# Fourth convolution in bf16, its side taps in four 64x64 quarters, images 1 and 3 with swapped column parity

## What was changed

- The fourth convolution's image moves from `img` (fp32r) to a buffer of its own in bf16, `img3`, which POOL clears after the all-reduce; VectorE waits for that ahead of `round_inner`.
- Its weights move to `w3` (bf16), and a copy with its two halves of partitions exchanged, `w3x`, is made by two transfers on SP's queue.
- The third convolution writes images 1 and 3 with their halves of partitions exchanged (odd columns in partitions 0 to 63). Its weights move to `w2`, 192 columns wide, so that columns 64 to 191 are the same weights with the output halves exchanged. The fourth convolution reads images 1 and 3 with `w3x`, and its output is in the usual order again.
- The side taps of the fourth convolution become matmuls of 64 x 64. With one image of either order four of them use the four quarters of the array, and each image's two write different partitions of its bank, so there is no wait for a swap (`side_taps3`).
- `inner_normalisation` moves ahead of the first convolution's statistics.

The number of matmuls stays: 12 main and 16 side matmuls.

```diff
-        wq = sb("wq", [4, 6, 128], F32R)
+        wq = sb("wq", [2, 6, 128], F32R)
+        w2 = sb("w2", [5, 192], F32R)
+        w3 = sb("w3", [3, 192], BF16)
+        w3x = sb("w3x", [3, 192], BF16)
+        img3 = sb("img3", [NB, PAD], BF16)
...
+            sp.wait_ge(wq_ready[3], 4)
+            for half in range(2):
+                sp.dma_start(w3x[64 * half:64 * half + 64], w3[64 - 64 * half:128 - 64 * half]).then_inc(w3x_in, 16)
...
+            def main_weights(k, b, kh):
+                if k < 2:
+                    return wq[:, k, kh, :]
+                if k == 2:
+                    return w2[:, kh, 64 * (b % 2):64 * (b % 2) + 128]
+                return (w3, w3x)[b % 2][:, kh, 0:128]
...
+            def side_taps3(even, odd, begin=(), stop=()):
+                top, low = slice(0, 64), slice(64, 128)
+                pe.wait_ge(w3x_in, 32)
+                for a in range(2):
+                    for to_even in (True, False):
+                        for b in (even, odd):
+                            q = low if to_even == (b == even) else top
+                            o = top if to_even else low
+                            last = mm(ps[o, BANKS[1][b], :], (w3, w3x)[b % 2][q, a, 128:192],
+                                      image3(b, a + 1, -1, q) if to_even else image3(b, a, 1, q),
+                                      start=b in begin and a == 0, stop=b in stop and a == 1)
+                            if a == 1 and not to_even and b in stop:
+                                last.then_inc(conv_done[3], 1)
...
-            pe.wait_ge(wq_ready[3], 7)
-            convolve(3, 0)
-            convolve(3, 1)
-            side_taps(3, 0, 1)
-            swap_images()
-            side_taps(3, 1, 0, stop=True)
-            convolve(3, 2)
+            pe.wait_ge(wq_ready[3], 4)
+            pe.wait_ge(img3_zero, 1)
+            main_taps(3, 0, 0)
+            main_taps(3, 1, 0)
+            side_taps3(0, 1, stop=(0, 1))
+            main_taps(3, 2, 0)
             arrived(3, 3, 0)
-            side_taps(3, 2, 3, begin=True)
-            swap_images()
-            side_taps(3, 3, 2, stops=(2,))
-            swap_image()
+            side_taps3(2, 3, begin=(3,), stop=(2,))
             main_taps(3, 3, 0, begin=False, stop=True)
...
+                if k == 3:
+                    out(w3[:, :, 0:128], taps)
+                    out(w3[:, 0:2, 128:192], sides)
+                    dve.wait_ge(wq_ready[3], 2)
+                    zero(w3[0:64, 0, 64:128])
+                    zero(w3[64:128, 2, 0:64])
+                    return
+                out(w2[:, 0:3, 0:128], taps)
+                out(w2[:, 0:3, 128:192], taps[:, :, 0:64])
+                out(w2[0:64, 3:5, 64:128], sides[0:64])
+                out(w2[64:128, 3:5, 0:64], sides[64:128])
+                out(w2[64:128, 3:5, 128:192], sides[64:128])
...
-            for b in range(NB - 1):
+            inner_normalisation()
+            for b in range(NB):
                 link_stats(0, b)
-            link_stats(0, 3)
...
             tanh_weights(2)
             tanh_weights(3)
-            inner_normalisation()
...
-                V.tensor_scalar(image(0, b), as_rows(q_in[:, b % 2, :]), LEVELS, None, ALU.min).then_inc(q_ready, 1)
+                V.tensor_scalar(image3(b), as_rows(q_in[:, b % 2, :]), LEVELS, None, ALU.min).then_inc(q_ready, 1)
...
             G.memset(wq[:].bitcast(F32), 0.0).then_inc(wq_zero, 1)
-            pool.wait_ge(wq_zero, 1)
+            G.memset(w2[:].bitcast(F32), 0.0).then_inc(wq_zero, 1)
+            G.memset(w3[:], 0.0).then_inc(wq_zero, 1)
+            pool.wait_ge(wq_zero, 3)
...
             G.partition_all_reduce(wmax_all[:], wmax[:], 128, bass.bass_isa.ReduceOp.max).then_inc(wmax_done, 1)
             pool.wait_ge(wmax_done, 1)
+            G.memset(img3[:], 0.0).then_inc(img3_zero, 1)
+            pool.wait_ge(img3_zero, 1)
             pool.wait_ge(pv_done, NB * JT)
             G.memset(hblk[:], 0.0).then_inc(hblk_zero, 1)
```

More of the change, by code:

```diff
@@ L216, in image, with image3 @@
             return img[q, part, b, first:first + H * PITCH].rearrange("q (r s) -> q r s", s=PITCH)[:, :, 0:S2]
+        def image3(b, kh=1, ds=0, q=slice(0, 128)):
+            first = 1 + PITCH * kh + ds
+            return img3[q, b, first:first + H * PITCH].rearrange("q (r s) -> q r s", s=PITCH)[:, :, 0:S2]
         def head(p):
@@ L236, in build @@
         conv_done = sems("conv_done", 4)
-        wq_ready = sems("wq_ready", 4)
+        wq_ready, w3x_in, img3_zero = sems("wq_ready", 4), sem("w3x_in"), sem("img3_zero")
         wq_zero, borders_zero, hblk_zero = (sem(n) for n in ("wq_zero", "borders_zero", "hblk_zero"))
@@ L399, in arrived, with side_weights @@
                     pe.wait_ge((hi_done, lo_done)[part], NB * k + b + 1)
+            def main_weights(k, b, kh):
[4 more added lines that the diff above has]
+                return (w3, w3x)[b % 2][:, kh, 0:128]
+            def side_weights(k, b, q, a):
+                if k < 2:
+                    return wq[q, k, 3 + a, :]
+                return w2[q, 3 + a, 64 * (b % 2):64 * (b % 2) + 128]
             def main_taps(k, b, part, begin=True, stop=False):
                 arrived(k, b, part)
+                if k == 3 and b % 2:
+                    pe.wait_ge(w3x_in, 32)
                 for kh in range(3):
-                    last = mm(ps[:, BANKS[k % 2][b], :], wq[:, k, kh, :], image(part, b, kh),
+                    last = mm(ps[:, BANKS[k % 2][b], :], main_weights(k, b, kh),
+                              image(part, b, kh) if k < 3 else image3(b, kh),
                               start=begin and part == kh == 0, stop=stop and kh == 2)
@@ L412, in side_taps @@
                 n, down = (3, 0) if k < 2 else (2, 1)
-                last = (1 if k < 3 else 0, n - 1)
-                for part in range(last[0] + 1):
+                last = (1, n - 1)
+                for part in range(2):
                     for a in range(n):
@@ L417, in side_taps @@
                         end = (part, a) == last
-                        o = mm(ps[:, BANKS[k % 2][odd], :], wq[64:128, k, 3 + a, :],
+                        o = mm(ps[:, BANKS[k % 2][odd], :], side_weights(k, odd, slice(64, 128), a),
                                image(part, odd, a + down, -1, slice(64, 128)),
                                start=begin and part == a == 0, stop=end and odd in ends)
-                        e = mm(ps[:, BANKS[k % 2][even], :], wq[0:64, k, 3 + a, :],
+                        e = mm(ps[:, BANKS[k % 2][even], :], side_weights(k, even, slice(0, 64), a),
                                image(part, even, a, 1, slice(0, 64)), start=False, stop=end and even in ends)
@@ L491, in _ @@
             average(1)
-            pe.wait_ge(wq_ready[2], 7)
+            pe.wait_ge(wq_ready[2], 8)
             for b in range(NB - 1):
@@ L900, in tanh_weights, with out, zero @@
                 w = wtmp[:, k - 2, 0:n]
+                taps = w[:, 0:NA].rearrange("q (a n) -> q a n", n=128)
+                sides = w[:, NA:n].rearrange("q (a n) -> q a n", n=64)
+                def out(o, i):
+                    V.tensor_scalar(o, i, MAGIC, LEVELS / 2, ALU.subtract, ALU.subtract).then_inc(wq_ready[k], 1)
+                def zero(o):
+                    V.memset(o, 0.0).then_inc(wq_ready[k], 1)
                 dve.wait_ge(wq_ready[k - 2], 5)
@@ L903, in tanh_weights @@
                 link(V.tensor_scalar(w, w, LEVELS, MAGIC, ALU.mult, ALU.add))
[L904 to L911, removed]
+                dve.wait_ge(wq_zero, 3)
+                if k == 3:
[10 more added lines that the diff above has]
+                out(w2[64:128, 3:5, 128:192], sides[64:128])
+                dve.wait_ge(wq_ready[2], 5)
+                zero(w2[0:64, 0, 64:128].bitcast(F32))
+                zero(w2[64:128, 2, 0:64].bitcast(F32))
+                zero(w2[64:128, 2, 128:192].bitcast(F32))
             first_half_of_b()
@@ L1042, in _ @@
             low_part(2, 3)
+            dve.wait_ge(img3_zero, 1)
             for b in range(NB):
```

## Baseline

| what | value |
|---|---|
| three runs | 165.84, 166.61, 166.64; median 166.61 |
| the profiled execution | 165.47, of which the span from first to last instruction is 163.7 |
| mean granted TensorE clock | 0.982 of full speed |
| TensorE matmuls busy | 147.1 (90% of the span) |
| VectorE busy | 110.9 (68%) |
| ScalarE busy | 89.7 (55%) |
| GpSimd busy | 56.9 (35%) |
| chain that ended last | TensorE 65%, VectorE 16%, issue 8%, ScalarE 5% |

### Its profile

The page is one execution under the profiler, slowest core; times in us unless marked ns, Lnnn a source line. Parts: engine busy times, 40 slices in busy tenths (PEclk is TensorE's granted clock), DMA queues, the critical chain, the costliest instruction groups (busy, mean ns, idle before and its releaser), DMA issues.

```text
span 163.7 us, 2908 instructions
## 1 busy us (share of the span) xinstructions
PE 147.1 (90%) x1094; PEld 72.5 (44%) x1094; DVE 110.9 (68%) x264; ACT 89.7 (55%) x147; POOL 56.9 (35%) x107
## 2 busy tenths in 40 slices
PE   7988999999999999999999997999699999999500
PEld 2253432323232422322347754784277647899300
DVE  2386599997699997999815454688860776515880
ACT  3346375757558876568706008992662433672480
POOL 6018999999999700000004000000190000000270
PEclk9999999999999999999999999999999999999975
DMA  3694000000000000000000000000000000000007
GB/s 97 130 326 195 4 0 2 0 2 0 0 6 0 0 0 0 0 4 0 0 0 0 0 2 4 0 0 0 0 0 4 0 0 4 4 4 2 0 6 252
DMA packets 1886, 4.29 MB, mean 26 GB/s; under 512 B 208, under 2 KB 592, under 8 KB 1744
## 3 DMA queue, kind: packets, MB, share of 16 engines
q1 hardware_dynamic: 1728, 3.98, 7.5%
q10 hardware_dynamic: 144, 0.13, 0.3%
HBM read 3.06 MB, written 1.05 MB: 25 GB/s over the span
## 4 chain that ended last, share of the span: by engine, by line
PE 65%; DVE 16%; issue 8%; ACT 5%; DMA 2%; ACTq 0%; DVEq 0%
PE ps L405 13%; PE ps L375 12%; PE ps L364 11%; PE ps L418 11%; DVE nmax L924 5%; PE ps L519 3%; DVE dz L832 3%; PE ps L570 2%; DMA wbc<-wa 2%; ACT box_t L616 2%; PE ps L460 2%; PE ps L338 2%; PE ps L327 2%; PE ps L579 2%; PE ps L421 1%
## 5 line engine op out<-in xcount | busy, mean ns | idle before, releaser
L616 ACT ACTIVATE probs<-ps,nmax 128x1024 f32<-128x1024 f32 x32 | 35.7, 1115 | 27.2 <-DVE nmax L924 26.7
L924 DVE TENSOR_REDUCE nmax<-ps 128x1 f32<-128x1024 f32 x32 | 39.0, 1220 | 6.5 <-PE ps L364 6.2
L375 PE MATMUL ps<-probs,dz 128*64 128x512 f32 x128 | 32.8, 615 | 1.1 <-DVE dz L832 0.9
L364 PE MATMUL ps<-c,b 64*128 64x512 f32 x128 | 32.0, 613 | 0.5 <-ACT probs L616 0.5
L405 PE MATMUL ps<-img,wq 128*128 128x512 f32 x84 | 23.7, 422 | 2.7 <-ACT img L616 1.7
L405 PEld LDWEIGHTS ps<-img,wq 128*128 128x128 f32 x84 | 14.9, 189 | 12.5 <-issue 5.4
L418 PE MATMUL ps<-img,wq 64*128 64x512 f32 x72 | 19.4, 414 | 0.2
L421 PE MATMUL ps<-img,wq 64*128 64x512 f32 x72 | 19.5, 415 | 0.0
L364 PEld LDWEIGHTS ps<-c,b 64*128 64x128 f32 x128 | 11.0, 186 | 18.3 <-issue 9.3
L375 PEld LDWEIGHTS ps<-probs,dz 128*64 128x64 f32 x128 | 6.5, 135 | 24.6 <-DVE dz L832 12.4
L839 DVE TENSOR_TENSOR img<-y,img 128x512 fp32r<-128x512 f32 x12 | 8.9, 739 | 9.8 <-ACT y L616 9.8
(11 more groups left out here) (152 smaller groups left out, 201.9 us busy)
## 6 DMA issues: line engine op xcount, KB each, us to landing
wraw<-wconv SPq DMA_DIRECT2D x1, 1152.0 KB, 8.8
xd<-x SPq DMA_DIRECT2D x4, 256.0 KB, 5.5
out<-box_t SPq DMA_DIRECT2D x4, 256.0 KB, 2.8
consts<-cst SPq DMA_DIRECT2D x1, 327.0 KB, 5.8
wdd<-wa SPq DMA_DIRECT2D x1, 192.0 KB, 2.4
parm<-par SPq DMA_DIRECT2D x1, 163.0 KB, 2.4
wbc<-wa ACTq DMA_DIRECT2D x1, 131.0 KB, 3.8
```

The costliest lines, as they stand in the source:

```text
L364: last = mm(o[:, 512 * p:512 * p + 512], b32[across, b % 2, j], c32[across, b % 2, :], start=True, stop=True)
L375: last = mm(y[64 * p:64 * p + 64, :], dz[:, g % 4, :], probs[:, g % 3, 512 * p:512 * p + 512], start=False, stop=t == JT - 1)
L616: return nc.scalar.activation(o, i, f, **kw)
L924: V.tensor_reduce(nmax[:, i:i + 1], slot(("S", i)), AX.X, ALU.min).then_inc(max_ready, 1)
```

## Expected

TensorE was taken to set the start of VectorE's four output steps, which set the fourth convolution's end. Terms -1.34 and +0.75 sum to -0.59; on the median 166.61 that gives 166.02, said as 166.0, range 164.6 to 167.3.

## Timing with the edit

Faster: a run takes 0.74% less time than it did.

The changed kernel takes 165.09 (median of 22 runs), the kernel before 166.51 (22 runs beside them). The ratio is 0.9926 with a 95% interval of 0.9907 to 0.9945, so 1.23 are gained (0.92 to 1.55). The ratio leaves out the executions that took over 1.5% more than the fastest of their kernel; the medians are of all of them and lie 1.42 apart. The forecast was 166.0 with a range of 164.6 to 167.3: the time lies inside, but the sum behind it was -0.59, half of what came. The profiled execution took 165.04, its span 163.2.

A forecast was written before the change was run, and what follows sets the result against it.

The forecast's parts named there:

- The fourth convolution: Term: bf16 main taps and side taps in four quarters let VectorE's four output steps start earlier; gain 1.34.
- The wait behind the memset: Term in the attention: POOL's img3 memset holds VectorE's dz to its end, delaying what follows by 0.75.
- the 0.1 of slack: In the attention: TensorE's weight load waiting for dz was to absorb some 0.1 of dz's 0.85 delay.
- The path: Behind the late dz: the next score's minimum on VectorE and TensorE's weight load, both queued, 0.75 late.
- What is hidden: Early memsets, moved inner normalisation, changed weight steps and SP's w3x transfers fit idle time or come early enough; cost nothing.
- The forecast's own case: Whole kernel: conv gain 1.1 to 1.6 and wait 0.5 to 0.9, giving 165.5 to 166.4; chance 0.48.
- No wait: Rival in the attention: the memset leaves dz alone, so the gain of 1.34 stays whole; 165.3, chance 0.30.
- within 0.5%: Outcome for the whole kernel: a difference under 0.83 us, not to be told from none; chance 0.48.
- Pairs: Rival in the fourth convolution's side taps: quarters run two at a time, 0.46 less gain; 166.5, chance 0.08.
- slow rows: Rival in the fourth convolution: bf16 image rows stream at half rate, main matmuls cost 0.43; 168.4, chance 0.07.
- the memset did not meet a later step: Refers to a rival in the attention: memset lands later, holding a weight step, 0.61 slower overall; 167.2, chance 0.07.

The follow-up runs named there:

- e2: Kernel before plus one POOL memset of 2320 bf16 elements of an unused tile behind the all-reduce; ratio 1.0055 to the kernel before.
- e3: Changed kernel with img3 twice as long, so POOL's memset behind the all-reduce takes longer; ratio 1.0111 to the kernel before.
- c_after: The changed kernel run once more, nothing altered; 165.32, ratio 0.9953 to the kernel before.
- e1: Changed kernel with the memset of img3 moved to POOL's start; 166.0, ratio 0.9971 to the kernel before.
- e2b: Second trace of the kernel before plus an idle POOL memset of 2320 elements behind the all-reduce; one run, 104.87 from first weight-maximum step to end.
- e6: Changed kernel with inner_normalisation back at its old place behind tanh_weights(3); ratio 0.9953 to the kernel before.
- e7: Changed kernel with img3 cleared early and the two side taps of each quarter issued behind each other; ratio 0.9919 to the kernel before.
- e8: Changed kernel clearing only img3's borders, 272 elements in three memsets instead of 2320 in one; 165.35, ratio 0.9937 to the kernel before.

## Looking back

### Why the prediction was right, and where its sum was not

**The fourth convolution (-1.34 predicted, -1.23 measured): right by its mechanism.** TensorE was late for outer(0), the quarters run four at a time, main matmuls cost 0.22, and from outer(0) on VectorE sets the pace. The term off by 0.13 is the way from the main matmuls into the quarters. The prediction had 1.32 for the mains and 0.44 + 0.22 for the groups. Measured, the first quarter starts 130.61 - 129.15 = 1.46 after the start, the second four 0.25 after the first, and the last takes 0.39 to its end: 2.10, and 2.16 with VectorE's start, against 2.03. So the groups cost what was taken for them, 0.64, and begin 0.14 later. Part of it came back by steps of 1.12 in place of 1.13.

**The wait behind the memset (+0.75 predicted, +0.22 measured): the mechanism right, the term mis-sized.** e2 and e3 show the wait for what it is. The size hangs on when the memset ends, and I took that from the row of the all-reduce at 62.08, which in that profile began 0.58 after the second weight maximum ended (60.95 + 0.55 = 61.50). In all the other traces it began 0.13 to 0.15 after that maximum (61.58 + 0.55 = 62.13 to 62.26; c_after, e1, e2b and e3 likewise). That is 0.45 of the 0.53. Also dz ends 0.05 behind the memset, where I had added 0.25 - 0.05 = 0.20. Against that, the 0.1 of slack on TensorE was not there. The kernel before was thus a bad witness for one row. POOL idled 5.71 ahead of the all-reduce there, and 5.94 or more in the others; as if it needed about 5.7 behind its last step to be ready, which is a guess and was not tried. The path was right in part: the minimum queued behind dz did not become late, TensorE's weight load did. With a start of 0.13 the step's own sum would have been 0.75 - 0.45 = 0.30, and the forecast 166.61 - 1.34 + 0.30 = 165.6.
The Trainium skill's page that the prediction weighed ("SBUF — State Buffer", section "Who interferes with whom") has a VectorE instruction in a two-port mode and a POOL instruction exclude each other for a whole instruction; its exception for a POOL instruction that only writes is for VectorE instructions with two SBUF inputs. The runs agree for a memset: dz grew from 0.25 to 0.47 and to 2.40 with the memset's end. Which mode dz is in, no run shows.

**What is hidden (0 predicted): nearly so.** The weight steps: from the first writing step to the step behind the zeros the third convolution's take 1.73 (106.61 to 108.34) and the fourth's 1.01 (109.33 to 110.34) after, 1.14 each before, 0.46 more together where I allowed 0.33, with 0.37 of idle time. So with the normalisation at its old place VectorE becomes the bound there, by 0.05 to 0.13 (e6). Clearing the weights and the two transfers show nowhere in the measures.

**The sum.** In the traces: -1.23 in the convolution and +0.22 at dz, -1.01 together. From the first weight-maximum step to the end it is -1.12 after and -1.06 in c_after; the 0.11 and 0.05 left over are not clear of the rounding of the spans and of what two traces of one kernel differ by. On the median of before beside these runs the two terms with their measured sizes give 166.51 - 1.01 = 165.50; 165.09 was measured. The forecast's own case reached from 165.5 to 166.4, so the time lies below it; it is in the range because that went down to the case of no wait. The forecast also put its largest chance on "within 0.5%", and the gain is 0.74% (0.55 to 0.93%). Both are due for the most part to the wait's size. The 0.41 between 165.50 and 165.09 no trace shows; the interval of the gain (0.92 to 1.55) holds 1.01 as well.

**The rivals.** "No wait" named nearly the right time (165.3) for the wrong reason: the wait exists. "Pairs" and "slow rows" fall by the starts of the quarters and by 0.22 for a main matmul; the memset did not meet a later step.

**Two slips that change nothing.** In the wait, 64.75 - 63.92 is 0.83, not 0.85, and less the 0.1 of slack 0.73. In "slow rows" the terms add to 129.27 + 16 m (136.15 - 16 x 0.43), not 129.07, so that rival would decide from 0.32 on, not 0.33.

### What to carry to other kernels

A clearing on POOL is not free beside VectorE steps like dz: clear only what must be zero, or at a time when none of them is due, and size such a wait by the end of the POOL instruction, with a look at how far its start moves from run to run. Where an engine's pace takes over behind a stage (here VectorE's output steps), work out the gain from that engine's first start, not from the time that the other engine saves. When start-up varies by more than the effect, measure from a fixed step inside the trace.

### What the runs showed of the hardware that was not expected

- The order of the taps over the four quarters does not matter here: e7 behaves as e1 (2.18 against 2.14).
- Only some VectorE steps are held by POOL's memset. In e2b the minimum (128x1024) at 65.18 took 1.22 beside the memset at 64.91, its usual time, and only dz was stretched.
- A strided memset of 128 elements took 0.65 where one of 72 in rows of 18 took 0.16 (e8).
- TensorE's first matmuls do not always run at the same pace. TensorE's timeline of e2, a long start-up: the fillers, then eight matmuls of projections.

```profile
1.18 3.17 PE L302 MATMUL ps<-spin 128*128 128x512 bf16 x7 [1.18 <-DVE spin L789]
4.66 1.97 PE L329 MATMUL ps<-xd,wbc 64*64 64x512 f32 x4 [0.32 <-DMA wbc<-wa]
6.56 2.08 PE L345 MATMUL ps<-xd,wbc 64*128 64x512 f32 x4
```

  The same eight matmuls in the kernel before, whose seven fillers take 3.17 too:

```profile
4.51 1.08 PE L328 MATMUL ps<-xd,wbc 64*64 64x512 f32 x4 [0.17 <-DMA wbc<-wa]
5.52 1.13 PE L344 MATMUL ps<-xd,wbc 64*128 64x512 f32 x4
```

  A filler takes 3.17 / 7 = 0.45 in both, where it costs 0.22 later; the projections behind the fillers take about twice as long in e2, as if TensorE had left the slow pace by 4.5 in the one and not by 8.6 in the other. Over the twelve traces the first four take from 1.08 to 1.97; the next four take 1.13 in six traces and 2.03 to 2.08 in the other six. Meanwhile the page's row of the granted clock stands at 9 tenths or more in these slices of both, so it does not show the difference. What makes it long or short was not tried; the spread between the runs of one kernel is of the same size.
